# First routed layer: output transposes and sum at the fourth chunk; last layer: output integers as int16; two loops written out

**Trace summary.** One profiled execution on the slowest core, in us unless ns is written; L12 is line 12 of the kernel. 1 busy time (PEld: TensorE's weight loads), 2 busy tenths in 40 slices (PEclk: granted clock), 3 DMA queues, 4 the chain that ended last, 5 costly groups with the idle time before them and its releaser, 6 DMA issues. The chain is left out here.

```text
span 1653.6 us, 24210 instructions
## 1 busy us (share of the span) xinstructions
PE 1466.6 (89%) x8197; PEld 1036.9 (63%) x8197; DVE 1196.7 (72%) x2579; ACT 862.4 (52%) x1606; POOL 178.7 (11%) x172
## 2 busy tenths in 40 slices
PE   5999989898699999989979999999999988979408
PEld 5778775566466666566747877667766646645207
DVE  3888886698577677568866577877786658877895
ACT  2666644677366666567632333332333237857863
POOL 3111011112000000021410000000000011130000
PEclk9999999899899999999999999999999999999858
DMA  5000000421111211152202333443354312200001
GB/s 181 1 1 1 0 1 5 119 56 43 58 58 64 110 57 58 58 171 73 58 15 103 128 128 128 188 170 131 125 186 173 153 53 68 59 20 1 0 0 52
DMA packets 37901, 126.20 MB, mean 76 GB/s; under 512 B 10269, under 2 KB 13597, under 8 KB 26782
## 3 DMA queue, kind: packets, MB, share of 16 engines
q1 hardware_dynamic: 37790, 124.78, 21.8%
HBM read 103.38 MB, written 2.49 MB: 64 GB/s over the span
## 5 line engine op out<-in xcount | busy, mean ns | idle before, releaser
L1038 DVE TENSOR_REDUCE mP_a<-psY_a 128x8 f32<-128x512 f32 x192 | 125.2, 686 | 57.7 <-PE psY_a L858 57.2
L1866 ACT ACTIVATE xsh_f<-xs_f 128x512 fp32r<-128x512 f32 x128 | 79.9, 631 | 159.6 <-DVE xs_f L2111 159.5
L774 ACT ACTIVATE probs_a<-psX_a 128x512 f32<-128x512 f32 x192 | 113.3, 597 | 54.6 <-PE psX_a L885 52.7
L1623 DVE SCALAR_TENSOR_TENSOR g_f<-psU_f,cols_f1w,t_f 128x512 f32<-128x512 f32 (+1 forms) x104 | 77.9, 749 | 61.1 <-ACT t_f L1439 59.3
L1977 PE MATMUL psX_f<-xs_f,wo_f2w 128*128 128x512 f32 x256 | 119.6, 598 | 2.1 <-DVE xs_f L2111 1.5
L885 PE MATMUL psX_a<-xs_a,ks_a 128*128 128x256 f32 x384 | 95.7, 331 | 4.4 <-ACT xs_a L763 4.4
L1524 PE MATMUL psO_f<-h_f,w_f1w 128*128 128x512 f32 x192 | 98.4, 595 | 0.4 <-DVE h_f L1635 0.4
L1439 ACT ACTIVATE t_f<-psU_f,cols_f1w 128x512 f32<-128x512 f32 (+1 forms) x104 | 71.2, 685 | 52.8 <-PE psU_f L1509 52.1
L1045 DVE RECIPROCAL heads_a<-psV_a 128x256 f32<-128x256 f32 x48 | 84.1, 1753 | 16.2 <-PE psV_a L898 16.2
L858 PE MATMUL psY_a<-ks_a,xs_a 96*128 96x256 f32 x384 | 90.1, 335 | 5.1 <-issue 2.4
L2115 DVE TENSOR_TENSOR xsl_f<-xs_f,xsh_f 128x512 fp32r<-128x512 f32 x128 | 87.8, 686 | 7.7 <-ACT xsh_f L1866 6.2
(11 more groups left out here) (436 smaller groups left out, 3865.7 us busy)
## 6 DMA issues: line engine op xcount, KB each, us to landing
spread_f<-f_routes SPq DMA_DIRECT2D x16, 1024.0 KB, 5.5
wq_f2w<-f_routes SPq DMA_DIRECT2D x16, 1024.0 KB, 4.7
wk_f2w<-f_routes SPq DMA_DIRECT2D x16, 1024.0 KB, 4.7
wv_f2w<-f_routes SPq DMA_DIRECT2D x16, 1024.0 KB, 4.7
ring_f2w<-f_routes SPq DMA_DIRECT2D x16, 1024.0 KB, 4.7
xs_a<-qh_a SPq DMA_DIRECT2D x168, 64.0 KB, 2.0
xs_a<-ql_a SPq DMA_DIRECT2D x84, 64.0 KB, 2.0
xs_a<-probs_a SPq DMA_DIRECT2D x36, 64.0 KB, 2.0
```

The source lines that it names most:

```text
L774: nc.scalar.activation(probs[:, b % 2, g, :, :], psX[g % 2][:].rearrange("p (e t) -> p e t", e=2), ACT.Exp, scale=float(dv) ** -0.5).then_ ...
L1038: nc.vector.tensor_reduce(mP[:, b % 2, h // 2, col:col + 8], psY[h % 2][:].rearrange("p (h k) -> p h k", h=8), axis=AX.X, op=ALU.max).then ...
L1623: nc.vector.scalar_tensor_tensor(g_[r, g % 2, :], psU[g % 2][r, 0, :], cols[r, k:k + 1], t3[r, g % 2, :], ALU.add, ALU.mult).then_inc(s("h ...
L1866: nc.scalar.activation(xsh[:, e % RING, :], xs[:, e % RING, :], ACT.Copy).then_inc(s("x_high").sem, 1)
```

**Starting point.**

| | before |
|---|---|
| time, median of 3 | 1661.84 us (1659.64 to 1661.89) |
| profiled execution | 1655.69 us, span 1653.6 us |
| busy: PE, DVE, ACT, POOL | 89%, 72%, 52%, 11% of the span |
| PE busy in 100 to 140 us (wide attention, in the loop) | 39.59 of 40.00 us |
| PE busy in 60 to 100 us (the same, written out) | 39.17 of 40.00 us |
| PE busy in 564 to 596 us (feed-forward of layer 1, in the loop) | 31.91 of 32.00 us |
| PE busy in 1620 to 1653 us (end of the last layer) | 28.09 of 33.00 us |

**Computes.**

```python
# layer 0 attention (16 heads, 64 context keys)
q, k, v = x @ Wq, context @ Wk * SCALE, context @ Wv
out = softmax(q @ k) @ v @ Wo + bo
# layer 1 feed-forward: 8 experts of 176 hidden rows, 2 chosen per token, and a shared one
scores = softmax(xf @ gate_w.T); _, idx = top_k(scores + gate_b, 2)
rw = zeros(T, E).at[arange(T)[:, None], idx].add(scores[idx])
h = silu((xf @ w1 + b1) * (xf @ w3 + b3))
y = sum_e rw * (h @ w2 + b2)      # plus the shared expert
# layer 3 feed-forward: every tensor quantised to int16 by its largest value
def act_qdq(x):
    scale = max(max(abs(x)) / 32767, 1e-12)
    return clip(round(x / scale), -32768, 32767) * scale
o = act_qdq(gate * up)
return o @ lpbq_dequant(w_down).T
```

**Change tried.** In the first feed-forward with routes per token (layer 1), `out_T` goes from the eighth chunk to the fourth on TensorE, and `add` from the ninth to the fourth on VectorE; the wait for `x_added` goes from the eleventh chunk to the fifth, ahead of the gate's logits. In the last layer ScalarE writes the output integers as int16 into a free half of `up`, without a wait for TensorE, and VectorE copies them into qb as float32. The loops of the wide attention and of layer 1's feed-forward are written out.

```diff
 # wide attention
-            for g in range(BODY):
-                step(g // TPI, g, g)
-            with eng.Fori(1, ITERS // 2 - 1) as i:
-                for g in range(BODY):
-                    step(2 * i + g // TPI, i * BODY + g, g)
-            for g in range(BODY):
-                step(ITERS - 2 + g // TPI, TILES - BODY + g, g)
+            for n in range(TILES):
+                step(n // TPI, n, n % BODY)
 # feed-forward of layer 1
-            body(0, True, False)
-            with eng.Fori(1, ITERS // 2 - 1) as i:
-                body(i, False, False)
-            body(ITERS // 2 - 1, False, True)
+            for i in range(ITERS // 2):
+                body(i, i == 0, i == ITERS // 2 - 1)
 # ... TensorE
+                        if k == 3 and not (first and p == 0):
+                            if front:
+                                pe.wait_ge(s("xT_ready").sem, s("xT_ready").at(j + 2))
+                            out_T(j - 1)
                         if front and k == 4:
-                            front_logits(j + 1, 1 - p)
-                        if k == 7 and not (first and p == 0):
-                            if front:
-
-                                pe.wait_ge(s("gate_logits").sem, s("gate_logits").at(2 * j + 4))
-                            out_T(j - 1)
-                        if front and k == 10:
                             if not (first and p == 0):
                                 pe.wait_ge(s("x_added").sem, s("x_added").at(j * TPI))
+                            front_logits(j + 1, 1 - p)
+                        if front and k == 10:
                             front_parts(j + 1)
 # ... VectorE
-                        if k == 8 and not (first and p == 0):
+                        if k == 3 and not (first and p == 0):
                             add(j - 1)
 # last layer
+        def out_q(r):
+            return up[:, r, W // 2:W].bitcast(I16)
 # ... ScalarE
-                    if r >= 2:
-                        act.wait_ge(s("ffn_out").sem, s("ffn_out").at(r - 1))
-                    nc.scalar.activation(qb[:, r % 2, :], gt[:, r, :], ACT.Identity, bias=magic[:], scale=inv[:, O:O + 1])\
-                        .then_inc(s("o_scaled").sem, 1)
+                    nc.scalar.activation(out_q(r), gt[:, r, :], ACT.Copy, scale=inv[:, O:O + 1]).then_inc(s("o_scaled").sem, 1)
 # ... VectorE
-                    nc.vector.tensor_scalar(qb[:, r % 2, :], qb[:, r % 2, :], -MAGIC, None, ALU.add).then_inc(s("o_int").sem, 1)
+                    if r >= 2:
+                        dve.wait_ge(s("ffn_out").sem, s("ffn_out").at(r - 1))
+                    nc.vector.tensor_copy(qb[:, r % 2, :], out_q(r)).then_inc(s("o_int").sem, 1)
```

**Outcome.** The edit hardly moved the run time (-0.32%).

The kernel after takes 1655.62 us, the median of 12 runs (1651.63 to 1659.19), against 1660.61 us, the median of 12 runs of the kernel before (1656.05 to 1664.5). The ratio is 0.9968 with a 95% interval of 0.9958 to 0.9977, that is 5.0 us less as the difference of the medians, and 3.8 to 7.0 us by the interval. The profiled execution is one of the slower of its kind: 1657.23 us with a span of 1655.2 us, longer than the profiled one before. So the two spans can't be set against each other; the stretches that the change touches can.

What follows compares the result with a forecast made beforehand. TensorE was taken to bound both places where work moves. Terms of 1.0 us (move), 0.8 us (last layer) and 0.5 us (loops) were put at 1 to 2.5 us less, likeliest 2: 1659.8 us, range 1655.8 to 1662.9.

Steps and rivals of the forecast that it cites:

- the loops: Written-out loops of the wide attention and layer 1's feed-forward: 0.5 us less, PE being as busy inside the former.
- the last layer: Last layer's output: TensorE's wait of 0.26 us in every second iteration goes, three times, 0.8 us less.
- the prediction's own terms: Layer 1's feed-forward 1.0 us, the last layer 0.8 us and the written-out loops 0.5 us less.
- The move: Layer 1's feed-forward: sum saves 0.59 us, transposes cost 0.43 us; about 0.16 us an iteration, 1.0 us over six.
- The reserve for a slow copy: Last layer: if reading int16 makes VectorE's copy twice as long, the first copy gives the 0.8 us back.

**Why the prediction was wrong in its size.**

The kernel became 5.0 us faster (ratio 0.9968, 0.9958 to 0.9977), to 1655.62 us, where 1659.8 us with a range from 1655.8 us was forecast. The main cause is the first routed layer: its iterations went from 32.73 to 32.27 us inside the loop and from 32.44 to 32.27 us outside, 2.2 us over the six that carry both the sum of the iteration before and the routing of the next. The last layer gives 1.1 us. The loop of the wide attention gives nothing that its rows show. That makes 3.3 us that are located. The rest, 1.7 us of the difference of the medians, is not located; the interval allows 0.5 to 3.7 us for it.

Of the 4.2 us between the forecast time and the measured one, 1.2 us is the base: the forecast started from 1661.84 us, the median of three runs, and the twelve runs of the kernel before have 1660.61 us. The gain itself was 5.0 us where 2.0 us were forecast. Of these 3.0 us more, the loops make 0.6 us (1.1 against 0.5), the last layer 0.3 us (1.1 against 0.8), and 0.3 us were rounded off the prediction's own terms, which make 2.3 us. The other 1.7 us are the rest that is not located.

**The move was sized rightly.** In each of the six iterations of the kernel before, TensorE waits once, 0.7 to 0.8 us, for VectorE, which is late in the stretch where it does the routing and, in the old place, the sum. The prediction took the sum's 0.59 us off that late stretch and put the transposes' 0.43 us on TensorE ahead of it, which leaves 0.16 us an iteration. Outside the loop, where nothing else changed, the period fell by 0.17 us. The transposes had been free in the stretch that VectorE paces, and in the new place they gave three quarters of the sum's gain back.

**The step that failed is the one on the loops: "PE is as busy inside the loop of the wide attention as in the written-out tiles before it, so there is little to win", with 0.5 us.** It read one loop and charged both by it. For the wide attention it holds: four tiles take 25.15 us in the loop and 25.14 us written out, TensorE paces them (busy for 39.59 of 40.00 us in the loop), and the whole change with that loop put back took 1655.32 us, a ratio of 0.9967 to the kernel before, against 0.9968 with it written out. For the first routed layer it doesn't hold. There VectorE paces the stretch with the routing, and inside the loop its sequencer, which issues its instructions, works out the value of a wait in a register (an ALU operation of 40 ns ahead of each multiplication of the two halves, in the loop alone). From the start of a small operation to the multiplication behind it goes 0.31 us there instead of 0.22 to 0.23, three times an iteration. That the loop costs this is measured: with that loop alone written out, the iterations inside it went from 32.73 to 32.45 us. Over its four iterations that is 1.1 us, as much as the move brings. That it is the ALU operation which costs this is argued from its place. The rows for it lay in the trace of the kernel before: two written-out iterations at 32.43 and 32.45 us next to four looped ones at 32.72 and 32.73.

**The last layer was mis-sized a little.** In every second iteration TensorE's weight loads waited 0.26 us for integers that ScalarE, held by an earlier product, had made late. The prediction named this wait and gave it three times 0.26 us, 0.8 us; it is gone. Measured from the first to the last sum it was 1.0 us, since the wait of the weight loads is not all of the pause. Another 0.1 us ahead of the first product is gone, as ScalarE's pass to int16 is 0.1 us shorter than the pass with the rounding constant (1.56 against 1.67 us). The reserve for a slow copy was not needed: the copy from int16 took 0.95 us, the f32 subtraction 0.96 us. The Trainium skill, "VectorE: DVE Perf Modes", section "Mode 2×_2P — use both read ports for one tensor", says that an operation with one source tensor in SBUF can use both read ports for it and make two results a cycle, and that one with two tensors cannot do this. The trace agrees: 0.95 us for this copy, 1.75 us for the product of two int16 tensors of the same size.

**What the profiles show beyond that is the clock.** The profile before has TensorE at the lower level (granted clock 0.50) in the first pass of the last layer's output products, which makes that pass 4.61 instead of 2.99 us, and the one after has not. This 1.6 us is not put down to the change: with the loop of the wide attention alone written out, the old form kept the upper level (2.99 us), and in the whole change with that loop kept, the new form fell to the lower one. From ScalarE's start to the last sum the new form is 1.1 us shorter with the fall (26.06 against 27.17 us) and without it (24.44 against 25.54 us). The Trainium skill, "TensorE: Matmul & The Clock Gate", section "What's actually happening", says that the gate's watch runs freely and does not start anew with the kernel. The profiles agree with it as far as they go: of eight, one of each kernel run here, five have the fall, four of five with the old form and one of three with the new. Eight are too few to say whether the form changes how often it comes.

**What stays open.** The totals are too coarse for the parts: with the last layer's change alone the ratio was 1.0001 (0.9984 to 1.0018), with the loop of layer 1's feed-forward alone 1.0 (0.9986 to 1.0014), with the move alone 1.0004 (0.9987 to 1.0022). With the loop of the wide attention alone it was 0.9974 (0.9957 to 0.9991), which its profile doesn't support and which the whole change with that loop kept contradicts, as it gains as much as without it. In the traces, the move alone gave 0.7 us and layer 1's loop alone 0.8 us over the six iterations, and both together 2.2 us; the missing 0.7 us are three single iterations that were 0.2 to 0.36 us longer than their neighbours, without a cause found.

The mean granted clock of the runs allows an estimate of its share in the totals. Among the 58 runs of the kernel before that stand beside the experiments, 0.001 more of it goes with 0.9 us less. With that taken off, the 6.2 us between the means of the whole change with the wide attention's loop kept and of the kernel before become 5.0 us (clock 0.9621 against 0.9608); the 3.7 us of that loop alone written out become 2.0 us (0.9626 against 0.9607); and the 2.7 us of the whole change with the last layer's old form become 3.6 us (0.9598 against 0.9608), where its rows show 2.2 us. Each of these is good to about 1 us. So the mean clock doesn't account for the rest, and within this accuracy the rest is there without the last layer's part too. What it is stays open.

**What to carry to other kernels.**

Before a loop is called free, compare the period inside it with the period of the same work written out, for each loop by itself: the sequencer's register work costs nothing where another engine sets the pace, and cost this kernel 0.09 us at a time where the engine that does it is the late one. Before work is moved out of a late stretch, ask which engine was idle there: the part that was free in the old place is paid for in the new one. Where single profiles differ by several microseconds in parts that no one touched, take the gain from the periods of the touched stretch and leave the totals to many runs.

**What the runs showed that was not expected.**

TensorE's granted clock fell from 1.00 to 0.50 for some 3 us within the first pass of the last layer's output products, 0.8 to 1.1 us after the first product had started, in five of the eight profiles. Ahead of that product TensorE had been idle for 1.97 to 2.06 us in four profiles of the old form and for 1.99 us in one of the new form. It did not fall after 1.50 us, nor after 2.91 and 3.05 us of idle time in two others, so a longer pause was not what made it fall. The pause's length differs with the 28 matmuls that stand ahead of it to keep TensorE busy, in which the clock rose sooner or later: they took 9.0 to 9.1 us in the five, 8.0 us in the two with the long pause and 9.45 us in the one with the short pause. The run-to-run spread goes with the clock: of the runs of the kernel before, one of 1667.3 us has a mean granted clock of 0.955 and one of 1656.14 us has 0.964.
